# Second expert pass in group order, results loaded during the turns, pair sums on TensorE

**Profiler page.** The page is one execution under the profiler, slowest core; times in us unless marked ns, Lnnn a source line. Parts: engine busy times, 40 slices in busy tenths (PEclk is TensorE's granted clock), DMA queues, the critical chain, the costliest instruction groups (busy, mean ns, idle before and its releaser), DMA issues. The chain is left out here.

```text
span 2005.1 us, 46000 instructions
## 1 busy us (share of the span) xinstructions
PE 1831.6 (91%) x16219; PEld 1273.6 (64%) x16219; DVE 1532.0 (76%) x3499; ACT 1231.2 (61%) x2193; POOL 967.6 (48%) x871
## 2 busy tenths in 40 slices
PE   5898999989998899999999999889999999977992
PEld 4678988845555556666666666456666666756771
DVE  4542566667877899999999999667787887888985
ACT  2443455556554567777777777667777777745772
POOL 0000000015453688888888888701345454457773
PEclk9999999999999899999999999999999999988996
DMA  8885454569930000000000000010000000025786
GB/s 286 321 292 165 151 186 141 174 263 419 420 158 2 12 11 12 11 11 11 11 11 11 11 11 11 28 42 24 19 13 21 15 13 14 22 83 146 201 236 218
DMA packets 128782, 210.61 MB, mean 105 GB/s; under 512 B 28131, under 2 KB 95876, under 8 KB 119244
## 3 DMA queue, kind: packets, MB, share of 16 engines
q1 hardware_dynamic: 120044, 192.22, 28.3%
q0 software_dynamic: 6624, 12.70, 1.8%
q10 hardware_dynamic: 1920, 3.11, 0.4%
HBM read 99.29 MB, written 111.44 MB: 105 GB/s over the span
## 5 line engine op out<-in xcount | busy, mean ns | idle before, releaser
L1378 POOL TENSOR_TENSOR b_pool_c<-b_pool_b 128x512 f32<-128x512 f32 x384 | 492.2, 1290 | 107.5 <-ACT b_pool_b L1309 58.1
L1309 ACT ACTIVATE b_pool_b<-b_pool_a,c_b 128x1024 f32<-128x1024 f32 x384 | 436.7, 1150 | 174.5 <-DVE b_pool_a L1520 157.9
L1520 DVE TENSOR_TENSOR b_pool_a<-b_p_s,lot 128x1024 f32<-128x1024 f32 x384 | 454.4, 1215 | 47.3 <-PE b_p_s L1155 43.7
L1153 PE MATMUL b_p_s<-c_x_hi,c_w_hi 128*128 128x512 f32 x384 | 294.6, 767 | 1.8 <-DVE b_pool_a L1520 1.8
L1160 PE MATMUL b_p_y<-b_pool_c,lot 128*128 128x512 f32 x384 | 195.9, 591 | 0.0
L1160 PE MATMUL b_p_p<-b_pool_c,lot 128*128 128x512 f32 x384 | 194.9, 591 | 0.0
L816 POOL TENSOR_SCALAR lot<-lot 128x128 f32<-128x128 f32 x1 | 0.6, 552 | 386.1 <-DMA lot<-in_half 386.1
L1409 DVE TENSOR_TENSOR b_pool_b<-b_p_s,lot 96x384 f32<-96x384 f32 x256 | 124.6, 546 | 43.6 <-PE b_p_s L1024 43.3
L738 POOL TENSOR_TENSOR d_ln_rstd<-d_ln_var,d_ln_power 128x2 f32<-128x2 f32 x48 | 34.1, 710 | 248.8 <-DVE d_ln_var L734 248.6
L1155 PE MATMUL b_p_s<-c_x_hi,c_w_lo 128*128 128x512 f32 x384 | 152.3, 397 | 0.0
L1154 PE MATMUL b_p_s<-c_x_lo,c_w_hi 128*128 128x512 f32 x384 | 152.1, 396 | 0.0
(11 more groups left out here) (398 smaller groups left out, 4462.7 us busy)
## 6 DMA issues: line engine op xcount, KB each, us to landing
slots<-b_pool_c SPq DMA_DIRECT2D x55, 1040.0 KB, 23.4
e_wb<-e_weights SPq DMA_DIRECT2D x111, 164.0 KB
band_scratch<-a_work SPq DMA_DIRECT2D x16, 1024.0 KB, 5.4
a_work<-z_scratch SPq DMA_DIRECT2D x64, 256.0 KB, 3.8
a_work<-band_scratch SPq DMA_DIRECT2D x16, 1023.5 KB, 8.1
z_scratch<-a_work SPq DMA_DIRECT2D x56, 256.0 KB, 2.3
lot<-in_Wc SPq DMA_DIRECT2D x16, 512.0 KB, 6.3
e_xb<-slots SPq DMA_DIRECT2D x111, 65.0 KB
```

Of the source, the lines that this page charges most:

```text
L1153: nc.tensor.matmul(p_h[q % SLOTS][:, 0:WIDE], w1_hi[:, q, :], x_hi[s][:, :], start=True, stop=False)
L1309: nc.scalar.activation(hid[q % SLOTS][:, :, :], gelu_in[q % SLOTS][:, :, :], ACT.Gelu, bias=b1[:, q:q + 1]).then_inc(s_ge, 1)
L1378: nc.gpsimd.tensor_tensor(both[q % SLOTS][:, :], hid[q % SLOTS][:, 0, :], hid[q % SLOTS][:, 1, :], ALU.add).then_inc(s_bo, 1)
L1520: v.tensor_tensor(gelu_in[q % SLOTS][:, :, :], p_h[q % SLOTS][:, 0:WIDE].unsqueeze(1).to_broadcast([128, 2, WIDE]), shares[s][:, :, :], AL ...
```

**Old kernel.**

| | before |
|---|---|
| median of three runs, us | 2011.95 |
| the profiled execution's own time, us | 2006.92 |
| its span, us | 2005.1 |
| PE busy, us (share) | 1831.6 (91%) |
| DVE busy | 1532.0 (76%) |
| ACT busy | 1231.2 (61%) |
| POOL busy | 967.6 (48%) |
| granted TensorE clock, mean | 0.974 |
| first load of a block's rows issued, us from the span's start | 1786.6 |
| last transpose of a block on PE | 1963.2 |
| first and last scatter of a block's results (POOL) | 1810.7, 1975.2 |
| loads of the groups' results issued | 1977.3 to 1982.9 |

**Task.**

```python
    h = h + _L1_attn_ref(_layernorm(h, axis=-1), ...)
    h = h + _L1_ffn_ref(_layernorm(h, axis=-1), ...)
...
        h = xf @ shared_w1 + shared_b1
        t = swiglu5(h, ...)
        z = t @ shared_w2 + shared_b2
        gate_probs = jax.nn.softmax(xf @ gate_w + gate_b, -1)
        w, idx = jax.lax.top_k(gate_probs, K)            # K = 2 of E = 16
        w = w / jnp.sum(w, axis=-1, keepdims=True)
        cw = jnp.sum(jax.nn.one_hot(idx, E, dtype=xf.dtype) * w[..., None], axis=1)
        he = jnp.einsum('nd,edh->enh', xf, expert_w1) + expert_b1[:, None, :]
        te = swiglu5(he, ...)
        oe = jnp.einsum('enh,ehd->end', te, expert_w2) + expert_b2[:, None, :]
        y = jnp.einsum('ne,end->nd', cw, oe)
        return (y + z).reshape(shape)
```

**Modification.** The first table's arithmetic moves from the end of attention into attention's loop (its steps 21 to 23), on 16 numbers a row in place of 768, and its transpose ahead of the last step's. The second table orders its 63 blocks by the routing stage that fills them, so that a group's rows are all done after a number of blocks that is known when the kernel is built; `COMPLETE` becomes [94, 95, 96, 97, 98, 99, 100, 101, 102, 110], and SyncE issues the load of groups 0 to 9 after the block load of that number. Groups 10 and 11 load after the blocks that can touch them. TensorE sums the two results of a token for groups 0 to 6 in PSUM, with an identity, after its last block; VectorE adds that sum, and for groups 7 to 11 it makes both additions as before. The diff, cut:

```diff
+STAGES, PAD, LARGE = NB * SP // WIDE - GROUPS_A + 1, 64, float(2 ** 23)
+CELLS = STAGES * E1
...
+    def keep_filled(self, dve, stage):
+        dve.wait_ge(self.s_carry, 2 * (GROUPS_A + stage) + 1)
+        self.nc.vector.tensor_scalar(self.filled[:, stage * E1:(stage + 1) * E1], self.carry[0:MAXB, :], 1.0 / BLK, None, ALU.mult)\
+            .then_inc(self.s_tab, 1)
+
+    def full_blocks(self, dve):
+        v, x, t, w, o = self.nc.vector, self.filled[:, 0:E1], self.lifted[:, 0:E1], self.whole[:, 0:E1], self.over[:, 0:E1]
+        dve.wait_ge(self.s_tab, 2)
+        dve.wait_ge(self.s_weights, 16 * (1 + E1 // PART))
+        v.tensor_scalar(t, x, LARGE, None, ALU.add).then_inc(self.s_tab, 1)
+        dve.wait_ge(self.s_tab, 3)
+        v.tensor_scalar(w, t, LARGE, None, ALU.subtract).then_inc(self.s_tab, 1)
+        dve.wait_ge(self.s_tab, 4)
+        v.tensor_tensor(o, w, x, ALU.is_gt).then_inc(self.s_tab, 1)
+        dve.wait_ge(self.s_tab, 5)
+        v.tensor_tensor(w, w, o, ALU.subtract).then_inc(self.s_tab, 1)
+        dve.wait_ge(self.s_tab, 6)
+        v.tensor_tensor(self.need[0][:, E1:2 * E1], w, self.own_first[:, :], ALU.subtract).then_inc(self.s_tab, 1)
         for i, d in enumerate((1, 2, 4, 8)):
+            dve.wait_ge(self.s_tab, 7 + i)
             src, dst = self.need[i % 2], self.need[1 - i % 2]
+            v.tensor_tensor(dst[:, E1:2 * E1], src[:, E1:2 * E1], src[:, E1 - d:2 * E1 - d], ALU.add).then_inc(self.s_tab, 1)
...
+    def blocks_touched(self, dve):
+        v, x = self.nc.vector, self.filled
+        dve.wait_ge(self.s_tab, 20)
+        for n in self.reach:
+            v.memset(n[:, 0:PAD], 0.0)
+        v.tensor_scalar(self.lifted[:, :], x[:, :], LARGE, None, ALU.add).then_inc(self.s_tab, 1)
+        dve.wait_ge(self.s_tab, 21)
+        v.tensor_scalar(self.whole[:, :], self.lifted[:, :], LARGE, None, ALU.subtract).then_inc(self.s_tab, 1)
+        dve.wait_ge(self.s_tab, 22)
+        v.tensor_tensor(self.over[:, :], x[:, :], self.whole[:, :], ALU.is_gt).then_inc(self.s_tab, 1)
+        dve.wait_ge(self.s_tab, 23)
+        v.tensor_tensor(self.edge[:, E1:E1 + CELLS], self.whole[:, :], self.over[:, :], ALU.add).then_inc(self.s_tab, 1)
+        dve.wait_ge(self.s_tab, 24)
+        v.tensor_tensor(self.reach[0][:, PAD:PAD + CELLS], self.edge[:, E1:E1 + CELLS], self.edge[:, 0:CELLS], ALU.subtract)\
+            .then_inc(self.s_tab, 1)
+
+    def add_up(self, dve, steps):
+        for i in steps:
+            dve.wait_ge(self.s_tab, 25 + i)
+            src, dst, d = self.reach[i % 2], self.reach[1 - i % 2], 2 ** i
+            self.nc.vector.tensor_tensor(dst[:, PAD:PAD + CELLS], src[:, PAD:PAD + CELLS], src[:, PAD - d:PAD + CELLS - d], ALU.add)\
+                .then_inc(self.s_tab, 1)
+
...
-        pe.wait_ge(self.s_tab, (12, 25)[t])
+        pe.wait_ge(self.s_tab, (17, 39)[t])
...
@@ -2365,6 +2388,7 @@
             norm_rows(1)
             steps(pe, body)
             end, s = NSTEP - 1, (NSTEP - 1) % 2
+            r.turn_table(pe, 0, p_p[1])
             turn(end, 1)
             r.rows(pe, r.NG - 2, p_t)
             r.route(pe, r.NG - 3, p_p[0])
@@ -2372,7 +2396,6 @@
             ln2.to_columns(pe, end - 1)
             output(end)
             ln2.to_rows(pe, end)
-            r.turn_table(pe, 0, p_p[1])
             pe.wait_ge(r.s_table, 1)
             r.prefix(pe, r.NG - 3, p_p[1])
             pe.wait_ge(s_dist, NT * NSTEP)
@@ -2704,8 +2727,13 @@
                     r.read_logits(dve, g // 2 - 3, p_pt)
                 if g >= 6 and g % 2 == 1:
                     r.read_prefix(dve, g // 2 - 3, p_pt)
-                if g // 2 - 3 == GROUPS_A - 1 and g % 2 == 1:
-                    r.count_full(dve)
+                if g == 2 * GROUPS_A + 5:
+                    r.keep_filled(dve, 0)
+                if g == 2 * GROUPS_A + 6:
+                    r.full_blocks(dve)
+                if g == 2 * GROUPS_A + 7:
+                    r.keep_filled(dve, 1)
+                    r.place_full(dve)
                 if here:
                     distances(g, 1)
                 key(3)
@@ -2732,6 +2760,7 @@
             dve.wait_ge(r.s_const, r.CONST)
             dve.wait_ge(r.s_set, r.SET)
             v.tensor_copy(r.carry[:, :], r.first[:, :]).then_inc(r.s_carry, 1)
+            r.prepare_tables(dve)
             keep(0, 0)
             for hp in range(NHP):
                 keys(0, 0, hp)
@@ -2744,18 +2773,16 @@
             negative_mean(ln2, 1, end - 1)
             r.read_logits(dve, r.NG - 3, p_p[0])
             r.choose(dve, r.NG - 3)
-            r.blocks_needed(dve, 0)
+            r.keep_table(dve, 0, p_p[1])
             store_h(end - 1)
-            r.add_up(dve, 3)
-            r.place_full(dve)
             residual(end, end % 2)
             r.masks(dve, r.NG - 3)
             r.hots_before(dve, v, r.NG - 3)
-            r.keep_table(dve, 0, p_p[1])
             ln2.statistics(dve, end)
             r.statistics(dve, r.NG - 2)
             negative_mean(ln2, 1, end)
             r.read_prefix(dve, r.NG - 3, p_p[1])
+            r.keep_filled(dve, 2)
             r.ranks(dve, v, r.NG - 3)
             shared.clip_gate(dve, 0, p_s[:, 1, :])
             r.normalise(dve, v, r.NG - 2)
@@ -2811,6 +2838,9 @@
         s_bt, s_bx, s_bm, s_bg, s_bu, s_bs, s_ba, s_bd, s_by = (
             sem("block_turned"), sem("block_x"), sem("block_up"), sem("block_gate"), sem("block_lift"), sem("block_swish"),
             sem("block_act"), sem("block_down"), sem("block_y"))
+        ON_PE = 7
+        q_sum = [p_a, p_s, p_t, p_x]
+        s_pairs = sem("pairs")
         s_yb = [sem(f"y_in{i}") for i in range(RF)]
         s_sum, s_fin, s_out = sem("first_sum"), sem("finished"), sem("stored")
 
@@ -2818,6 +2848,11 @@
         weights = r.weights
         blocks = slots.rearrange("(b p) c -> b p c", p=BLK)
 
+        def touched(g):
+            return (2 * N * (g + 1) + E1 * (BLK - 1)) // BLK
+
+        COMPLETE = [max(touched(GROUPS_A - 1) - 1, touched(g) - 1) + RL + (g if g < GROUPS_A else 0) for g in range(NG)]
+        COMPLETE = [k for k in COMPLETE if k < MAXB]
         SHARED = (0, 1, 7, 13, 19, 25, 33, 43, 53, 63, 73, 83)
 
         def store(eng, g):
@@ -2840,6 +2875,11 @@
             def load_weights(k, expert):
                 sp.dma_start(wb[k % RL][:, :], weights[bass.ds(expert, 1), :, :].rearrange("e p c -> (e p) c"))\
                     .then_inc(s_load[k % RL], 16)
+
+            def load_y(g):
+                sp.dma_start(yb[g][:, :, :, :],
+                             again[g * 2 * N:(g + 1) * 2 * N, :].rearrange("(p n i) c -> p n i c", p=128, i=2))\
+                    .then_inc(s_yb[g], 16)
 
             def numbers(t, k, row, top):
                 first = k - BLOCKS_A * t
@@ -2860,20 +2900,12 @@
                     for k in range(k0, min(k0 + AT, end)):
                         load_rows(k, starts_at[k - k0])
                         load_weights(k, experts[k - k0])
-
-            for i in range(RY):
-                sp.wait_ge(s_back[i], 16 * len(range(i, MAXB, RY)))
-
-            def load_y(g):
-                if g >= RF:
-                    sp.wait_ge(s_fin, g - RF + 1)
-                sp.dma_start(yb[g % RF][:, :, :, :],
-                             again[g * 2 * N:(g + 1) * 2 * N, :].rearrange("(p n i) c -> p n i c", p=128, i=2))\
-                    .then_inc(s_yb[g % RF], 16)
-
-            for g in range(RF):
-                load_y(g)
-            for g in range(RF, NG):
+                        if k in COMPLETE:
+                            load_y(COMPLETE.index(k))
+
+            for g in range(len(COMPLETE), NG):
+                for k in range(touched(g - 1), min(touched(g), MAXB)):
+                    sp.wait_ge(s_back[k % RY], 16 * (k // RY + 1))
                 load_y(g)
             sp.wait_ge(s_out, 16 * HALVES * NG)
 
@@ -2941,6 +2973,19 @@
                     if 3 <= step < 3 + GB:
                         shared.down(pe, g, range(step - 3, step - 2), p_a)
 
+            for g in range(ON_PE):
+                pe.wait_ge(s_yb[g], 16)
+                if g == 0:
+                    pe.wait_ge(shared.s_kept, NG)
+                if g == 2:
+                    pe.wait_ge(s_bx, MAXB)
+                if g >= 4:
+                    pe.wait_ge(s_fin, g - 3)
+                for i in range(2):
+                    last = nc.tensor.matmul(q_sum[g % 4][:, :].rearrange("p (n c) -> p n c", n=GB), ident[:, :], yb[g][:, :, i, :],
+                                            start=i == 0, stop=i == 1)
+                last.then_inc(s_pairs, 1)
+
         @block.scalar
         def _(act):
             def block_x(k):
@@ -3055,6 +3100,7 @@
                     r.number_rows(dve, v, NG - 1)
                 if k == 6:
                     r.read_prefix(dve, NG - 2, p_s)
+                    r.keep_filled(dve, 3)
                     r.ranks(dve, v, NG - 2)
                 if k == 7:
                     r.places(dve, NG - 2)
```

(104 more changed lines are left out.)

**Predicted.** Three things bind in turn: VectorE's first table at the end of attention, GpSimd's scatters during the turns, then the tail of loads, additions and stores. Sum: 2011.95 - 9.5 - 2 + 3 = 2003.5 us, range 1996 to 2010.

**Effect.** The edit hardly moved the run time (-0.23%).

The changed kernel took 2007.79 us (median of 17 runs, 2002.97 to 2011.69) where the kernel before took 2012.57 us in the runs beside it (17 runs, 2007.05 to 2015.12). The ratio is 0.9977, with a 95% interval of 0.9969 to 0.9985: 0.23% or some 4.7 us less. A later comparison gave 0.9991 (0.9978 to 1.0004), so the gain is small however it is counted, and the interval of the later comparison includes no gain at all.

The account below looks back on a forecast made before the run.

Parts of the forecast that it names:

- faster: Whole kernel: the changed kernel takes less time than before, chance 0.86; within 0.2% 0.08, slower 0.06.
- the price of the ten loads: Block loads near the end of the turns: ten 1.8 us loads delay the last blocks; GpSimd's 8 us backlog absorbs most, 3 us lost.
- The tail: After the last scatter: TensorE's turns end near 1967.7, ScalarE's stores trail to about 1992.5, end at 1995.5, 9.5 us earlier.
- the prediction's two gains: 9.5 us from the earlier end after the last scatter, and 2 us from moving the first table at the end of attention.
- The sums on TensorE: After TensorE's turns: seven pairs at about 2 us end near 1982; VectorE then owes five groups at 1.42 us, to 1990.
- The first table: End of attention: moved into steps where TensorE is fuller and VectorE nearly full; 2 of TensorE's 3.1 us wait gained.
- The second table: During the turns: as many short operations as before, hidden behind GpSimd's backlog; no term in the sum.

**Why the prediction was right in its direction and too large in its size.**

The time, 2007.8 us, lay in the stated range of 1996 to 2010 and on the faster side, but 4 us above the forecast of 2003.5: about 4.7 us were gained, not 8.5, and in a second comparison only some 2 (0.9991, 0.9978 to 1.0004). The word "faster" rests on the first comparison: the second can't tell the change from no change, and a result within 0.2% was given a chance of 0.08.

**The main cause.** The change takes ten of the twelve result loads out of the tail, and these loads, placed in the queue ahead of the last blocks' loads, delay the last blocks and with them the end by more than half of what the early loading gains. With the ten loads issued after the last block's load, and nothing else altered, the kernel took 0.9945 (0.9931 to 0.9959) of the time before instead of 0.9977. Counted in each trace from the same instruction (the routing's first prefix product), its end came 10.1 us sooner than that of the kernel before, and the change's only 2.9 us, at the low edge of what the timed runs say (3 to 6 us): the ten loads cost 7.2 us in the traces. With five loads between and five behind the ratio was 0.9955, beside 0.9991 for the change on the same chip.

**What failed: the price of the ten loads.** The prediction saw that they would come ahead of the last blocks' loads, and put 3 us on it, since GpSimd was some 8 us of scatters behind TensorE and would absorb most. The price was 7.2 us at the end. Two things were left out.

The first is the path. GpSimd's backlog did take up a part: the loads made its last scatter 4.9 us later but TensorE's last transpose 8.0 us later. But the end of the changed kernel doesn't hang from the last scatter. It hangs from TensorE's last turn, behind which stand seven pair sums and VectorE's five groups; VectorE began the first of these groups 8.2 us after the last scatter had been issued. No backlog stands between a late block and that path.

The second is the size. Nine of the ten loads, at some 1.8 us each (twelve took 22 us in the kernel before), enter within 15 us, beside blocks that already kept the DMA engines at 0.8; the engines then ran at 1.05 for 20 us, and TensorE stood for weights seven times, 6.9 us in all. After the first two of these pauses (0.99 and 1.85 us) its granted clock fell to 0.50, from 1958.6 to 1972.2. A block's up products then took 1.06 us instead of 0.60, and in the ten us from 1960 TensorE was busy for 8.44 with five blocks, some 1.7 us each where the kernel before spent about 1.0 at the full clock, so that even without waiting it was slower than GpSimd's 1.28. Blocks followed each other by 2.1 us, the backlog was used up, and GpSimd paused 0.5 to 1.8 us seven times, 6.0 us beyond its usual 0.30 each. With the loads behind the blocks the clock was 1.00 and there was no such pause. What the delay would be at the full clock was not measured, so the shares of the clock and of the wait for data stay open.

The Trainium skill, in "DMA: Bandwidth & Descriptors", section "Queues, rings and completion order", says that on each DMA engine a queue's descriptors are consumed in the order of its ring. The traces fit this: the same ten loads from the same queue, behind instead of ahead, gave the blocks back their pace. That alone doesn't tell the order in the ring from the sharing of full DMA engines, which no run here separated.

**The tail.** It was put at 9.5 us gained, for a last turn of TensorE that ends near 1967.7. The turn ended at 1981, but the mechanism held, and its own terms were somewhat long: a pair on TensorE took 1.72 us, not 2; a group on VectorE 1.33, not 1.42; and the stores' issues kept up, so that the end came 4.4 us after the last addition. With the loads out of the blocks' way the end came 10.1 us sooner than before, where the prediction's two gains (9.5 and 2) come to 11.5.

**The sums on TensorE.** The prediction took them as part of the gain and didn't ask what VectorE would need alone. Seven pairs at 1.72 us stand in front of five groups at 1.33, 18.7 us, where VectorE alone needs 12 x 1.33 = 16.0 and can start sooner. With all additions on VectorE the end came 4.3 us earlier in the trace than the change's and the time was 0.9968 (0.9954 to 0.9981) of the one before, an interval that overlaps the change's. What saves time in the tail is the early loading and not the sums in PSUM.

**The first table.** TensorE's 3.1 us of waiting at the end of attention was taken for a loss of which 2 us would come back. None did: the first block was transposed 342.5 us after the prefix product, 342.2 before. VectorE was early now, but the eight output products it needs took 3.75 us at half the clock instead of 1.97 and began 0.7 us later, and it stood 3.25 us for them; the input of the last layernorm came at the same time. With the table's short arithmetic put back at the end, the first transpose came at 341.9. A wait of one engine was read as a gain without asking what the other would wait for next.

**The second table.** It was said to cost nothing behind GpSimd's backlog. With the tables alone changed the kernel took 1.001 (1.0 to 1.0021) of the time before and the last scatter came 1.7 us later, of which 0.4 at the first block and the rest within the first thirty. The kernel before has one profile, so this size is uncertain, and its cause stays open.

**What to carry to other kernels.**

A load that moves from an idle stretch into a busy one is paid for by whatever stands behind it in the queue. Put bulk loads that aren't needed yet behind the last of the small ones that are, even if that starts them later: here that was worth 7 us of the trace. Ask of each backlog whether the end still hangs from the engine that has it. Before spreading a sum over two engines that work in turn, compare the chain with the one engine alone.

**What the runs showed of the hardware.**

- Loads in the queue delayed TensorE's last block about in proportion (3.7 us by five 512 KB loads, 8.0 us by ten), but GpSimd, which had a backlog, was delayed by 2.1 us over ten scatters by five and by 6.0 to 6.4 us by ten. In the window from 1960 to 1970 TensorE's granted clock was 1.00 with none, 0.83 with five and 0.50 with ten.
- Adding two 128x512 f32 tiles by two products with an identity takes TensorE 1.72 us at the full clock; two additions on VectorE take 1.33 us.
- Code that is the same but for three short VectorE instructions reached its first prefix product between 1455.3 and 1463.0 us in eight profiles. That spread of 7.7 us is larger than the effect of the change, so the traces could only be compared from a common instruction on.
